# A long convolution on one core: the transposes of x move from TensorE to VectorE and DMAs

## The edit

Each x tile is cut into 32x32 blocks, and VectorE transposes every block within itself (`turn_blocks`, 512 positions at a time) into a tile `V`. Sixteen DMAs a tile, each from one group of 32 partitions to another, put the blocks where a full transpose has them, into `W` (`move_blocks`). ScalarE writes the high part from `W` (`u_hi`) and GpSimd the low part. TensorE's transposes of x and their PSUM evictions are gone. The x tile of step k is now a window of the second half of channel k and the first half of channel k+1, loaded and stored as one; `U` holds two windows where it held four channels. On the DMA queue a step now issues the Toeplitz loads of channel k+2, the load of window k+3, the sixteen moves of window k+2, the generator's row of channel k+3 and the store of window k.

```diff
         x_sb = [sb(f"x{r}", [P, L]) for r in range(UNROLL)]
-        U = [[sb(f"u{r}{p}", [P, NB, P], F32R) for p in ("hi", "lo")] for r in range(UNROLL)]
-        UF = sb("u_f32", [P, 2, 512])
+        V = [sb(f"v{i}", [P, 4, NB, QUAD]) for i in range(2)]
+        W = [sb(f"w{i}", [P, 4, NB, QUAD]) for i in range(2)]
+        U = [[sb(f"u{i}{p}", [P, NB, P], F32R) for p in ("hi", "lo")] for i in range(2)]
...
+        def last_window(k, lead):
+            return isinstance(k, int) and k + lead == H - 1
+
+        def turned_pieces(k, lead):
+
+            return (0, 1) if last_window(k, lead) else (2, 3) if isinstance(k, int) and k + lead == -1 else (0, 1, 2, 3)
+
+        def split_pieces(k, lead):
+
+            if isinstance(k, int) and k + lead == -1:
+                return ((2, 2), (3, 3))
+            return ((0, 0), (1, 1)) if last_window(k, lead) else ((0, 0), (1, 2), (2, 1), (3, 3))
+
+        def piece_no(k, lead, place):
+            return k * 4 + (4 * lead + 2 + place)
+
+        def landings(quad, u, lead):
+
+            return quad + (u + lead + (1 if (u + lead) % UNROLL == UNROLL - 1 else 0)) // UNROLL
+
+        def quad_of(k, q):
+            return q if q is not None else -1 if first(k) else QUADS - 1
+
+        def moved_blocks(w, g):
+            return W[w % 2][:, :, NM * g:NM * (g + 1), :].rearrange("p i m b -> p m i b")
+
+        def split_blocks(w, i, g):
+            return U[w % 2][i][:, NM * g:NM * (g + 1), :].rearrange("p m (i b) -> p m i b", i=4)
 
...
+            eng.dma_start(x_sb[UNROLL - 1][:, HALF:], x[:, 0, 0:HALF]).then_inc(x_loaded[UNROLL - 1], 16)
+
+            def window_of(tensor, w):
+                shifted = bass.AP(tensor.tensor, tensor.offset + HALF, [[H * L, P], [L, H - 1], [1, L]])
+                return shifted[:, bass.ds(w, 1), :].rearrange("b o l -> b (o l)")
+
+            for w in range(UNROLL - 1):
+                eng.dma_start(x_sb[w][:, :], window_of(x, w)).then_inc(x_loaded[w], 16)
...
-            for h in range(2):
-                store_k(h, PROLOGUE_GROUPS.index((True, h)))
-                load_toeplitz(h, h)
+            def move_blocks(k, lead, place):
+
+                eng.wait_ge(blocks_turned, piece_no(k, lead, 2 if last_window(k, lead) else 4))
+                r = place % UNROLL
+                rows = slice(NB // 2, NB) if isinstance(k, int) and k + lead == -1 else slice(0, NB // 2) if last_window(k, lead) else slice(0, NB)
+                for i in range(4):
+                    for a in range(4):
+                        eng.dma_start(W[place % 2][QUAD * a:QUAD * (a + 1), i, rows, :],
+                                      V[place % 2][QUAD * i:QUAD * (i + 1), a, rows, :]).then_inc(moved[r], 16)
+
+            move_blocks(-1, 0, UNROLL - 1)
+            move_blocks(-1, 1, UNROLL)
+            store_k(0, 0)
+            load_toeplitz(0, 0)
+            store_k(1, 1)
 
             def step(k, u, q):
-                r = (u + 3) % UNROLL
+                if exists(k, 2) and not first(k):
+                    eng.wait_ge(u_split, piece_no(k, 0, 4))
+                if exists(k, 2):
+                    load_toeplitz(k + 2, (u + 2) % UNROLL)
                 if exists(k, 3) and not first(k):
-                    eng.wait_ge(written, k * 16 + PAD_WRITES)
-                    eng.dma_start(x_sb[r][:, :], channel_of(x, k + 3)).then_inc(x_loaded[r], 16)
+                    r = (u + 3) % UNROLL
+                    eng.wait_ge(written, k * 16 + (PAD_WRITES + 16))
+                    if last_window(k, 3):
+                        eng.dma_start(x_sb[r][:, 0:HALF], x[:, H - 1, HALF:]).then_inc(x_loaded[r], 16)
+                    else:
+                        eng.dma_start(x_sb[r][:, :], window_of(x, k + 3)).then_inc(x_loaded[r], 16)
+                if exists(k, 2):
+                    move_blocks(k, 2, u + 2)
                 if exists(k, 3):
-                    store_k(r, group_no(k, 4))
-                if not first(k):
-                    for d in range(4) if final(k) else (3,):
-
+                    store_k(k + 3, (u + 3) % UNROLL)
+                if final(k):
+                    for d in range(4):
                         eng.wait_ge(y_out, y_no(k, d, True) + (Y_CREDIT + 1))
-                        cols = slice(CH * (4 + d) if final(k) and d > 0 else 0, CH * (5 + d))
-                        eng.dma_start(channel_of(out, k)[:, cols], x_sb[u][:, cols]).then_inc(written, 16)
-                if exists(k, 3):
-                    if not first(k):
-                        eng.wait_ge(y_ready, k * 8 + 4)
-                    load_toeplitz(k + 3, r)
+                        eng.dma_start(out[:, H - 1, HALF + CH * d:HALF + CH * (d + 1)],
+                                      x_sb[u][:, CH * d:CH * (d + 1)]).then_inc(written, 16)
+                    return
+                eng.wait_ge(y_out, k * 8 + (12 + Y_CREDIT))
+                if first(k):
+                    eng.dma_start(out[:, 0, 0:HALF], x_sb[u][:, HALF:]).then_inc(written, 16)
+                else:
+                    eng.dma_start(window_of(out, k), x_sb[u][:, :]).then_inc(written, 16)
 
             each_step(eng, step)
...
+                if exists(k, 1):
+                    for place, g in split_pieces(k, 1):
+                        eng.wait_ge(u_hi_done, piece_no(k, 1, place) + 1)
+                        eng.tensor_tensor(split_blocks(u + 1, 1, g), moved_blocks(u + 1, g), split_blocks(u + 1, 0, g).bitcast(F32),
+                                          ALU.subtract).then_inc(u_split, 1)
...
+            def u_hi(w, g):
+                eng.activation(split_blocks(w, 0, g), moved_blocks(w, g), ACT.Copy).then_inc(u_hi_done, 1)
+
+            for piece in (3, 4):
+                angle_tables(0, piece)
+            eng.wait_ge(moved[UNROLL - 1], 16 * MOVES)
+            for _, g in split_pieces(-1, 0):
+                u_hi(UNROLL - 1, g)
+            for h in range(2):
+                q_hi_of(h, h)
...
-                    if exists(k, 2):
-                        for g in INPUT_GROUPS[d]:
-                            split_hi(group_no(k, g), group_no(pk, g) % 2, u_hi(g, (u + 2) % UNROLL))
+                    if exists(k, 1):
+                        for place, g in split_pieces(k, 1):
+                            if d == max(place, 1):
+                                if place == 0:
+                                    eng.wait_ge(moved[(u + 1) % UNROLL], (landings(quad_of(k, q), u, 1) + 1) * (16 * MOVES))
...
+            def turn_blocks(r, g):
+                source = x_sb[r][:, 512 * g:512 * (g + 1)].rearrange("p (m a c) -> p m a c", m=NM, a=4)
+                eng.transpose(V[r % 2][:, :, NM * g:NM * (g + 1), :].rearrange("p a m b -> p m a b"), source).then_inc(blocks_turned, 1)
...
+            for w, pieces in ((UNROLL - 1, turned_pieces(-1, 0)), (0, turned_pieces(-1, 1))):
+                eng.wait_ge(x_loaded[w], 16)
+                for g in pieces:
+                    turn_blocks(w, g)
...
                     if exists(k, 2):
-                        for g in INPUT_GROUPS[d]:
-                            u_lo(group_no(k, g), group_no(pk, g) % 2, g, (u + 2) % UNROLL)
+                        for g in turned_pieces(k, 2):
+                            if d == g // 2:
+                                if g == 0:
+                                    eng.wait_ge(x_loaded[(u + 2) % UNROLL], (landings(quad_of(k, q), u, 2) + 1) * 16)
+                                    eng.wait_ge(moved[u], (landings(quad_of(k, q), u, 0) + 1) * (16 * MOVES))
+                                turn_blocks((u + 2) % UNROLL, g)
                     if not first(k) and d < 3:
...
-            def input_group(g, r, t, b):
-                eng.wait_ge(splits, t + 1)
-                for j in range(4):
-                    J = 4 * g + j
-                    ins = eng.transpose(ps_split[b][:, P * j:P * (j + 1)], x_sb[r][:, P * J:P * (J + 1)], ident[:, :])
-                ins.then_inc(transposed, 1)
-
-            def first_block(bank, r, c):
+            def block_of(c):
+                return 2 * ((c + NCH // 2) % NCH)
+
+            def first_block(bank, r, c, w):
 
                 n = CH + P if c < NCH - 1 else CH
-                product(bank[:, 0:n], [U[r][i][:, 2 * c, :] for i in range(2)],
+                product(bank[:, 0:n], [U[w % 2][i][:, block_of(c), :] for i in range(2)],
                         [TPK[:, r, i, 0:n] for i in range(2)], True)
 
-            def second_block(bank, r, c, passes=range(3)):
+            def second_block(bank, r, c, w, passes=range(3)):
 
                 if c < NCH - 1:
                     rhs = [TPK[:, r, i, 0:CH + 2 * P].rearrange("p (a n) -> p a n", n=P)[:, 0:4:3, :] for i in range(2)]
                     dst = bank[:, P:P + CH].rearrange("p (a n) -> p a n", n=P)
                 else:
                     rhs, dst = [TPK[:, r, i, 0:P] for i in range(2)], bank[:, P:CH]
```

(124 more changed lines are left out.)

8 lines of the change are left out of this document (removed).

## The computation

```python
def reference(x, length, log_dt, C, log_A_real, A_imag, D):
    mask = (jnp.arange(2048) < length[:, None]).astype(x.dtype)
    u = x * mask[:, None, :]
    # 64 complex modes per channel
    dt = jnp.exp(log_dt)
    A = -jnp.exp(log_A_real) + 1j * A_imag
    dtA = A * dt[:, None]
    Cs = (C[..., 0] + 1j * C[..., 1]) * (jnp.exp(dtA) - 1.0) / A
    K = 2.0 * jnp.einsum('hn,hnl->hl', Cs, jnp.exp(dtA[:, :, None] * jnp.arange(2048))).real
    # causal convolution along the sequence, by FFTs of length 4096
    y = jnp.fft.irfft(jnp.fft.rfft(u, n=4096) * jnp.fft.rfft(K, n=4096), n=4096)[..., :2048]
    y = y + u * D[:, None]
    return x + y * mask[:, None, :]
```

## The kernel as it stood

| what | value |
|---|---|
| median time of 3 runs | 1741.24 us (1740.94 to 1741.3) |
| profiled execution, its own time | 1741.18 us |
| its span in the trace | 1739.5 us |
| TensorE matmuls, busy | 1702.5 us (98%) |
| VectorE, busy | 1298.4 us (75%) |
| ScalarE, busy | 976.1 us (56%) |
| GpSimd, busy | 745.4 us (43%) |
| DMA moved | 306.58 MB, 51.6% of the 16 engines' span |

### Profiler output for the unedited kernel

One profiled execution on the slowest core, in us unless ns is written; L12 is line 12 of the kernel. 1 busy time (PEld: TensorE's weight loads), 2 busy tenths in 40 slices (PEclk: granted clock), 3 DMA queues, 4 the chain that ended last, 5 costly groups with the idle time before them and its releaser, 6 DMA issues.

```text
span 1739.5 us, 44283 instructions
## 1 busy us (share of the span) xinstructions
PE 1702.5 (98%) x12164; PEld 1688.3 (97%) x12164; DVE 1298.4 (75%) x3538; ACT 976.1 (56%) x2965; POOL 745.4 (43%) x1538
## 2 busy tenths in 40 slices
PE   3999999999999999999999999999999999999998
PEld 2999999999999999999999999999999999999998
DVE  7777777777777777777777777777777777777774
ACT  3555555555555555555555555555555555555553
POOL 5445434444444444344444344444444443544430
PEclk9999999999999999999999999999999999999999
DMA  3455655655555555455445545545554554555453
GB/s 91 139 169 187 181 181 173 188 182 173 190 180 180 180 181 189 165 190 186 174 177 186 187 166 192 182 175 187 177 187 169 187 192 167 186 180 184 166 195 128
DMA packets 81183, 306.58 MB, mean 176 GB/s; under 512 B 10897, under 2 KB 48402, under 8 KB 48530
## 3 DMA queue, kind: packets, MB, share of 16 engines
q1 hardware_dynamic: 81170, 306.42, 51.6%
HBM read 167.90 MB, written 138.48 MB: 176 GB/s over the span
## 4 chain that ended last, share of the span: by engine, by line
PE 97%; DVE 2%; ACT 0%; issue 0%; SPq 0%; DMA 0%; POOL 0%; ACTq 0%; DVEq 0%; POOLq 0%
PE ps_y L795 76%; PE ps_split L821 13%; PE ps_state L866 6%; PE ps_split L813 2%; PE ps_split L814 1%; DVE pair L635 0%; DVE pair L629 0%; DVE dve_prod L273 0%; ACT state_t L517 0%; DVE readout_real L691 0%; DMA d_in<-in_L_cond_D 0%; DVE state L750 0%; DVE red L572 0%; DVE e_t L592 0%; ACT readout_real L493 0%
## 5 line engine op out<-in xcount | busy, mean ns | idle before, releaser
L795 PE MATMUL ps_y<-readout_decay,state 128*128 128x384 f32 (+1 forms) x2688 | 658.5, 353 | 3.2 <-DVE state L750 3.2
L293 POOL TENSOR_TENSOR readout_decay<-fold,lam_s 128x128 fp32r<-128x128 f32 x254 | 97.9, 407 | 861.1 <-PE ps_y L795 861.1
L523 ACT ACTIVATE state<-ps_state 128x128 fp32r<-128x128 f32 x896 | 247.1, 276 | 384.5 <-PE ps_state L866 375.1
L757 DVE COPY_PREDICATED x<-mask,ps_y 128x256 f32<-128x256 uint8 x1024 | 450.7, 440 | 0.4 <-issue 0.4
L795 PEld LDWEIGHTS ps_y<-readout_decay,state 128*128 128x128 f32 x2688 | 422.9, 191 | 4.2 <-DVE state L750 4.2
L750 DVE TENSOR_TENSOR state<-ps_state,state 128x128 fp32r<-128x128 f32 x896 | 260.5, 291 | 217.9 <-ACT state L523 216.6
L517 ACT ACTIVATE state_t<-ps_y 128x128 f32<-128x128 f32 x896 | 248.3, 277 | 235.0 <-PE ps_y L795 235.0
L821 PE MATMUL ps_split<-ident,x 128*128 128x128 f32 x2048 | 289.8, 274 | 4.2 <-POOL u0lo L422 3.6
L821 PEld LDWEIGHTS ps_split<-ident,x 128*128 128x128 f32 x2048 | 244.5, 142 | 14.4 <-POOL u0lo L422 4.4
L866 PE MATMUL ps_state<-ident,state_t 128*128 128x128 f32 x896 | 247.0, 276 | 1.5 <-ACT state_t L517 1.5
L795 PE MATMUL ps_y<-toeplitz_proj_k,u0hi 128*128 128x256 f32 (+2 forms) x1024 | 235.7, 313 | 0.6 <-issue 0.6
(11 more groups left out here) (144 smaller groups left out, 2615.6 us busy)
## 6 DMA issues: line engine op xcount, KB each, us to landing
x<-in_x SPq DMA_DIRECT2D x128, 1024.0 KB, 5.5
out<-x SPq DMA_DIRECT2D x127, 1024.0 KB, 4.4
toeplitz_proj_k<-k_pad SPq DMA_DIRECT2D x256, 128.0 KB, 4.1
k_pad<-toeplitz_proj_k SPq DMA_DIRECT2D x128, 32.0 KB, 2.0
out<-x SPq DMA_DIRECT2D x1, 640.0 KB, 3.0
out<-x SPq DMA_DIRECT2D x3, 128.0 KB, 1.7
c_in<-in_L_cond_C SPq DMA_DIRECT2D x1, 64.0 KB
k_pad<-zero SPq DMA_DIRECT2D x1, 64.0 KB, 11.9
```

The source lines that it names most:

```text
L293: eng.tensor_tensor(QL[:, r, i, NQ:NQ + P].rearrange("p (a m) -> p a m", a=2), m, v[:, i, :, :], ALU.mult).then_inc(gen_ready, 1)
L523: eng.activation(S[:, pn % 4, 0, :], ps_state[pn % 2][:, 0:P], ACT.Copy).then_inc(s_hi, 1)
L757: eng.copy_predicated(x_sb[channel_place][:, cols], mask[:, cols], ps_y[number % 4][:, 0:CH]).then_inc(y_out, 1)
L795: ins = eng.matmul(dst, lhs[i == 2], rhs[i == 1], start=first and i == 0, stop=i == 2, skip_group_check=True)
```

## Measured

Run time went up by 23.8%.

The changed kernel takes 2155.75 us (median of 4 runs, 2153.96 to 2160.25) against 1741.27 us: a ratio of 1.238, with an interval of 1.236 to 1.241. It is 24% slower, 415 us.

The account below looks back on a forecast made before the run. TensorE bounded the kernel before; after the change the DMA queue's loop was tightest: landing 4.5, load 0.35, sixteen moves at about 0.42, row 0.59, store 0.37, taken as 12.5 us; 128 x 12.5 + 35 = 1635 us, range 1545 to 1750.

Parts of the forecast that it names:

- The transposes leave TensorE and free about 226 us there.: TensorE, line 821: removing 2,048 transposes of x, 13% of the chain, frees 0.13 x 1739.5 = 226 us.
- The loop on the DMA queue is the tightest: DMA issuing queue: each load of x waits for the previous store to land; about 12.5 us a step.
- about 0.42 us of issue a move: DMA issuing queue: assumed price of each of sixteen moves, with gaps and a busier DMA, giving 12.5 us a step.
- The way to the other side: DMA issuing queue: moves cost 0.5 us or more, the loop passes 13.9 us, time about 1810 us; slower 0.15.
- VectorE stays near 1298 us: VectorE: loses four subtractions of 689 ns a channel, gains four block transposes estimated the same size; 85% of the floor.
- GpSimd ends near 1411 us.: GpSimd: takes over four subtractions a channel of 1301 ns, 666 us, going from 745 to about 1411 us busy.
- The DMA carries 1 MB more a step and is busier.: DMA: 1 MB more beside the 2.4 MB of a step, a reason given for about 0.42 us a move.
- the forecast's floor of 1515: TensorE: the time it alone would allow without the transposes of x, about 1741 - 226 = 1515 us.

## Review

### Why the prediction was wrong

The main cause of the 415 us: every step issues sixteen small DMAs between groups of partitions on the one queue that also stores and loads x, each occupies that queue for 0.64 us (0.59 and a gap of 0.05), at 32 KB as at 64 KB, and the loop of load, moves, store and landing that goes through it is 16.3 to 16.5 us long, where TensorE's own work is about 11.9 (an estimate: TensorE's 1520 us of busy time in the fastest run, the last of this paragraph, over 128 steps). With one DMA of the same bytes in their place ("one move") the kernel took 1820 us instead of 2156; with thirty-two of half the size 3492 us, 0.65 us a step for each DMA more; with sixteen of half the bytes 2186 us. So 335 of the 415 us go with the number of moves. The other 80 lie under that loop: with one move, and GpSimd's subtraction for the low parts cut to 32 of 512 columns as well, the kernel took 1668 us, below the 1741 of before. (These kernels leave out part of the work: with one move the blocks stay in their partition groups, and the cut low parts keep older values.)

- **The transposes leave TensorE and free about 226 us there.** Right in kind, and by busy time 44 us too large: with one move and cut low parts TensorE is busy 1520.1 us, 182 less than the 1702.5 of before. In the changed kernel it was worth nothing, since TensorE ceased to bound the kernel.
- **The loop on the DMA queue is the tightest: 4.5 us until the store has landed, then load, sixteen moves, generator's row, store.** Right as a mechanism, and the store's landing is in it: with the load freed from that wait the kernel took 2045 us. The step that failed is one term of the sum, about 0.42 us of issue a move, taken near the lower end of a span of 0.35 to 0.59 us. The moves took 10.30 us, 0.64 each with the gap behind it. With 0.64 the same sum gives 4.5 + 0.35 + 10.3 + 0.59 + 0.37 = 16.1 us a step and 128 x 16.1 + 35 = 2096 us; measured were 16.29 us in the step shown, 16.51 on average, and 2156 us. (The 4.5 us, from issue to issue, held the store's 0.37 already, and gaps of 0.53 us were missing.) No row of the kernel before was a DMA from SBUF to SBUF. But the row nearest in size, the 32 KB store of the generator's row, took 0.59 us, and that is what a move took without its gap; the range ended at a price below 0.5. Sixteen times an unmeasured price deserved a wider range.
- **The way to the other side was named: 0.5 us a move or more, about 1810 us.** That is the mechanism that happened, at 0.64 us, and so at 2156 us in place of 1810. It was given a chance of 0.15, although the 0.59 us of the nearest row already met its condition. The forecast's 0.42 lies near the cheap rows, 0.35 us for a load of 1 MB; moves of 32 and of 64 KB cost the same, and more than that load.
- **VectorE stays near 1298 us, its block transposes costing what the low parts did.** The transposes did, 686 against 689 ns. The engine didn't: 1483 us. Two of its products with both inputs in SBUF take longer now that GpSimd subtracts the low parts (1273 against 475 ns and 949 against 416, together 170 of the engine's 185 us more), and its state operation, with one input in PSUM, doesn't (283 against 291); with the low parts cut the two are back at 421 and 416. In the changed kernel this isn't what costs the time: with sixteen moves and cut low parts it took 2186 us. With one move it is worth 152 us (1820 to 1668), partly through GpSimd's own load. The Trainium skill, page "SBUF — State Buffer", section "Who interferes with whom", says that "a DVE instruction with two SBUF inputs contends with a GpSimd instruction that reads SBUF". The trace agrees, 1273 against 475 ns beside 283 against 291.
- **GpSimd ends near 1411 us.** Right: 1387.
- **The DMA carries 1 MB more a step and is busier.** True, 441 instead of 307 MB, and not what made it slow: with one move and cut low parts the same 441 MB were moved in 1668 us, the DMA engines 80% busy.

The Trainium skill, page "Perfetto Trace Analysis", section "What "DMA-bound" means", lists a case in which the issuing engine's track is solid with DMAs, and says that this time is descriptor generation, not data movement. The trace agrees that it is not data movement: 10.39 us for half the bytes, 10.30 for all. What the queue does in that time no run here shows.

What stays open: 1668 us is still 153 above the forecast's floor of 1515, and TensorE's matmuls there wait 103 us for the state's low part from VectorE. Whether the missing transposes, which once filled such gaps, explain the rest wasn't tried. Nor was what sets the 0.6 us of a move: it is not the bytes, and one DMA of 1 MB over all 128 partitions of the same tiles, with more packets, took 0.53. Issuing half of the moves from a second queue wasn't tried either.

### What to carry to other kernels

Count the DMAs that one in-order queue issues in a step and price each by a row of its own kind; where none exists, start from the row nearest in size and let the range reach to dearer ones. (Here the nearest row, 32 KB at 0.59 us, was right to 0.05; the two skewed loads of 128 KB, 1.74 us together, would have been too dear.) A transfer split into sixteen is sixteen issue times in a row, and if the same queue also waits for a landing, both stand in one loop whatever the engines do. Work moved off the bounding engine gains only down to the next loop, and work put on GpSimd can cost VectorE's operations with two inputs in SBUF as well.

### What the runs showed that was not expected

The issue of a DMA doesn't get cheaper as it gets smaller: 0.35 us for a 1 MB load from DRAM, 0.53 for 1 MB between two SBUF tiles, and 0.59 (0.64 or 0.65 with the gap) for 64 KB and for 32 KB between groups of 32 partitions. The Trainium skill, page "DMA: Bandwidth & Descriptors", section "Issuing engines are not separate DMA queues", calls the time to initiate a DMA "usually small relative to the DMA itself". For a single move the trace agrees in part: in the changed kernel a move lands 2.7 us (median) after its issue begins, 0.59 us of which is the issue.

```profile
w<-v SPq DMA_DIRECT2D x2032, 64.0 KB, 2.7
```

But moves in flight overlap, and issues on one queue don't: sixteen moves a step are 10.3 us of issue. At the 264 GB/s that the kernel sustained with one move and cut low parts, their 1 MB would be about 4.0 us of transfer (an estimate).

After an idle gap of TensorE its clock was lower too. Stretches of the changed kernel around the 2.28 us gap (stretch, length, then busy us and count of TensorE, its weight loads, VectorE, ScalarE, GpSimd, then granted clock, DMA share, GB/s):

```profile
1024.00:1026.00 2.00, 1.82 (x13) 1.62 (x11) 0.64 (x2) 0.00 (x0) 0.00 (x0) 1.00 0.46 113
1026.00:1028.00 2.00, 0.00 (x0) 0.00 (x0) 0.09 (x1) 1.43 (x5) 0.72 (x1) 1.00 0.66 256
1028.00:1030.00 2.00, 1.90 (x7) 1.88 (x8) 1.87 (x3) 1.40 (x6) 1.78 (x2) 0.63 0.80 297
1030.00:1032.00 2.00, 2.00 (x10) 2.00 (x9) 1.99 (x6) 0.49 (x2) 1.28 (x1) 0.52 0.70 158
```

Until the gap the granted clock is 1.00; TensorE does nothing from 1026 to 1028 us, and then the clock is 0.63 and 0.52, near its lower level (1.2 instead of 2.4 GHz). A state transpose that took 0.27 us ahead of the gap takes 0.41 behind it:

```profile
1024.14 0.27 PE L916 MATMUL ps_state<-ident,state_t 128*128 128x128 f32 x1
1030.78 0.41 PE L916 MATMUL ps_state<-ident,state_t 128*128 128x128 f32 x1
```
Over the whole run the mean is 0.936, and 0.762 with thirty-two moves. The lower clock isn't what makes the kernel slow: the fall comes after the wait, and the queue, which sets the step, waited for compute engines less than 30 us in the whole run.
